# Cross-attention loop of a decoder block: products ahead of the projection in each unit

## The chip, the cores and the metric

The kernel runs on one core of a Trainium2 chip. The metric is the device time of one execution in microseconds; three runs of the kernel before gave 491.06, 491.40 and 491.54 us, a median of 491.4 us.

## What is computed

One post-norm decoder block in fp32, for 16 sequences of 56 tokens of width 128: self-attention with a linear position bias, cross-attention over 1500 context tokens per sequence, and a feed-forward part with 8 experts (top 2) and a shared one. The change touches the cross-attention alone (16 heads of 8 dimensions):

```
q = (Q @ Wq.T + bq).reshape(B, Sq, N_HEADS, HEAD_DIM).transpose(0, 2, 1, 3)
k = (K @ Wk.T + bk).reshape(B, Sk, N_HEADS, HEAD_DIM).transpose(0, 2, 1, 3)
v = (V @ Wv.T + bv).reshape(B, Sk, N_HEADS, HEAD_DIM).transpose(0, 2, 1, 3)
scores = jnp.einsum('bhqd,bhkd->bhqk', q, k) / jnp.sqrt(jnp.asarray(HEAD_DIM, q.dtype))
scores = scores + mask
attn = jax.nn.softmax(scores, axis=-1)
out = jnp.einsum('bhqk,bhkd->bhqd', attn, v)
out = out.transpose(0, 2, 1, 3).reshape(B, Sq, D_MODEL)
return out @ Wo.T + bo
```

## The kernel before, in words

Each engine has its own program, written out by hand, and the engines meet at semaphores. The cross-attention goes over 16 batches (one sequence each); a batch has 6 units of 250 context tokens. TensorE's program is unrolled over all batches; VectorE's, GpSimd's and SyncE's have the first two and the last two batches unrolled and a hardware loop over the others, two batches to a turn (`batches`).

In unit j of batch b, TensorE does three things (`body`, L868 to L905). It waits for the first half of this unit's exponentials and issues the **scores** of the next unit (L795; at j = 5 those of the next batch's unit 0). Then it issues one step of the **projection** of the next batch's context (`project`): at j = 0, 1, 2 a third of K (L662), at j = 3 and 5 a third of V (L671). Last it waits for the second half of the exponentials and issues the **products** of probabilities and values into the output bank (L807). At j = 4 a small matmul, `sum_terms` (L821), stands in the projection's place, and the second third of V follows the products.

All projections and the sum share one PSUM bank (PROJ_BANK), so each waits for `bank_read`, which VectorE raises when it has copied the result before out of it. VectorE works in order: three K copies (L677), the largest |K| (L943) and the terms of a bound (L949), the first V copy (L681), the bound read from the sum (L957), `worst` (L960) and `shift` (L961), then the second and third V copy. The copy of the finished output bank, `evacuate` (L967), opens the next batch's turn:

```python
for n in range(3):
    if n == 1:
        take_bound(b + 1, 1 - u)
    dve.wait_ge(proj_done, 6 * b + 4 + n)
    v_evacuate(nc.vector.tensor_copy, 1 - u, n, PROJ_BANK).then_inc(v_ready, 1)
    dve.wait_ge(v_ready, 3 * b + 1 + n)
    dve.sem_inc(bank_read, 1)
```

`out_free` tells TensorE that the output bank has been copied; the products of unit 0 wait for it. `shift_ready` holds the projection of unit 4 until the bound has been read out of the shared bank. ScalarE makes the exponentials (L932), two halves a unit, and waits for the scores and for `probs_free`, raised by the products. GpSimd spreads q for the batch after next (L687) once the batch's scores are done. SyncE loads the context of the batch after next when its buffer has been projected.

In the last batch nothing is left to project. At j = 0 and 1 the two passes of `gather_a.multiply` (L549) stand in its place, with a reciprocal by VectorE between them, and at j = 4 a small matmul (L893) that counts a check.

Of the kernel before, what the change touches and what calls it, by code (L numbers as in the profile page):

```python
# [41 lines left out]
NKC = SK // KC  # L42
# [14 lines left out]
NU = KT // UT  # L57
# [62 lines left out]
def build(nc, x, x_t, ctx_t, mask, w_t, bias_cols, rows, router_t, experts, b1, b2, constants, out):  # L120
    with ExitStack() as top:
        def sem(name):
            return top.enter_context(nc.semaphore(name))
# [527 lines left out]
        def cross_attention(top_b):  # L651
# [40 lines left out]
            with ExitStack() as st:  # L692
# [16 lines left out]
                v0_ready = sem("early_values")  # L709
                q_own_ready = sem("q_own_ready")  # L710
                proj_done = sem("proj_done")
                bank_read = sem("proj_bank_free")
                k_ready = sem("k_ready")
                v_ready = sem("values_ready")
                kmax_ready = sem("k_max_ready")
                terms_ready = sem("terms_ready")
# [4 lines left out]
                exp_done = sem("exp_done2")  # L721
                probs_free = sem("probs_free")
                out_free = sem("out_bank_free")
# [14 lines left out]
                def score_bank(n):  # L738

                    return 2 * (n % 3)  # L740

                def there(b):
                    return not isinstance(b, int) or b < B

                with nc.Block() as block:
# [42 lines left out]
                    def _(pe):  # L788
                        def scores(u, j):
                            for i in range(UT):  # L790
                                t = UT * j + i
                                for g in range(GROUPS):
                                    rows_ = slice(32 * g, 32 * g + 32)
                                    bank = score_bank(2 * j + g // 2) + g % 2
                                    last = nc.tensor.matmul(  # L795
                                        ps[0:KW, bank, i * GW:(i + 1) * GW], k_t[u][rows_, t * KW:(t + 1) * KW],
                                        q_own[u][rows_, :, :].rearrange("p h s -> p (h s)"), start=True, stop=True)
                            last.then_inc(scores_done, 1)

                        def product(u, j):  # L800
                            for i in range(UT):
                                t = UT * j + i
                                for n in range(2 * GROUPS):
                                    g = n % GROUPS
                                    h, w, at = (HPG * g, 3 * S, 0) if n < GROUPS else (HPG * g + 3, S, 3 * S)

                                    last = nc.tensor.matmul(  # L807
                                        ps[32 * g:32 * g + 32, OUT_BANK, at:at + w],
                                        values[u][0:KW, t, VC * h:VC * h + 32],
                                        probs[j % 2][0:KW, g, i * GW + at:i * GW + at + w],  # L810
                                        start=(t == 0 and n < GROUPS), stop=(t == KT - 1), skip_group_check=True)
                            last.then_inc(probs_free, 1)

                        def unit(multiply, u, n, m):
                            if not isinstance(m, int) or m > 0:
                                pe.wait_ge(bank_read, m)
                            multiply(u, n, PROJ_BANK).then_inc(proj_done, 1)

                        def sum_terms():
                            for g in range(GROUPS):  # L820
                                last = nc.tensor.matmul(ps[32 * g:32 * g + 32, PROJ_BANK, 0:H], ones[:, 0:32], terms[:, :],  # L821
                                                        start=True, stop=True)
                            last.then_inc(bound_done, 1)
# [31 lines left out]
                        def project(b, u, j):  # L855

                            if j == 0:
                                if isinstance(b, int) and b == 0:
                                    pe.wait_ge(q_ready, 2)
                                pe.wait_ge(ctx_in[1 - u], 8 * b + 16 + 8 * u)  # L860
                            if j < 3:
                                unit(k_matmul, 1 - u, j, 6 * b + j)
                            else:
                                if j == 4:
                                    pe.wait_ge(shift_ready, b + 2)
                                unit(v_matmul, 1 - u, j - 3, 6 * b + j)

                        def body(b, u):  # L868
                            for j in range(NU):
                                pe.wait_ge(exp_done, 2 * (NU * b + j) + 1)  # L870
                                if j + 1 < NU:
                                    scores(u, j + 1)
                                elif there(b + 1):
                                    pe.wait_ge(k_ready, 3 * b + 3)
                                    pe.wait_ge(q_own_ready, b + 2)
                                    scores(1 - u, 0)
                                if there(b + 1):
                                    if j == 4:
                                        pe.wait_ge(bank_read, 6 * b + 4)
                                        pe.wait_ge(terms_ready, b + 2)  # L880
                                        sum_terms()
                                    else:
                                        project(b, u, j)
                                elif j == 0:
                                    pe.wait_ge(bank_read, 6 * b)
                                    gather_a.multiply(1, PROJ_BANK)
                                elif j == 1:
                                    pe.wait_ge(gather_a.inv_ready, 1)
                                    gather_a.multiply(0, PROJ_BANK)
                                elif j == 4:  # L890
                                    pe.wait_ge(bad_ready, 2)
                                    pe.wait_ge(gather_a.att_ready, 1)
                                    nc.tensor.matmul(ps[:, PROJ_BANK, 0:2], ones[:, :], bad[:, :],  # L893
                                                     start=True, stop=True).then_inc(counted, 1)
                                if not isinstance(b, int) or b > 0:
                                    if j == 0:
                                        pe.wait_ge(out_free, b)
                                    if j % 2 == 0:
                                        pe.wait_ge(v_ready, 3 * (b - 1) + j // 2 + 1)
                                elif j == 0:  # L900
                                    pe.wait_ge(v0_ready, NKC)
                                pe.wait_ge(exp_done, 2 * (NU * b + j) + 2)
                                product(u, j)
                                if there(b + 1) and j == 4:
                                    project(b, u, j)  # L905

                        for b in range(B):
                            body(b, b % 2)
# [740 lines left out]
```

## Time and profile before

| | |
|---|---|
| median of 3 runs | 491.4 us |
| the profiled execution's own time | 493.25 us |
| span of its profile | 491.5 us |
| mean granted TensorE clock | 0.954 |
| TensorE matmul busy | 447.2 us (91%) |
| ScalarE busy | 268.6 us (55%) |
| VectorE busy | 215.1 us (44%) |
| GpSimd busy | 68.1 us (14%) |

Times in the views are microseconds from the start of the span. PE is TensorE's matmuls, PEld its weight loads, DVE is VectorE, ACT ScalarE, POOL GpSimd. In a timeline, instructions of one line that follow each other on an engine are merged: the row has the first one's start, the time until the last one's end, and the count. An fp32 matmul has two passes in it, so the 8 matmuls of one unit's scores are 16 records. Ends of matmuls are modelled and overlap what follows, so distances are read from start to start. In brackets is the idle time of the engine ahead of the row and what ended it by the profile. The cross-attention loop goes from about 87 to 359 us.

### The profile page before, as it was taken

How to read it: one execution, taken by the hardware profiler on the slowest of the kernel's cores; microseconds unless marked ns; L12 is line 12 of the kernel's file. 1: busy time of each engine (PE TensorE's matmuls, PEld its weight loads, DVE VectorE, ACT ScalarE, POOL GpSimd, SP SyncE). 2: the span in 40 equal slices, each digit the busy share in tenths (PEclk: the TensorE clock that was granted, in tenths of full speed). 3: DMA queues.
4: the chain of work that ended last, by engine and by line, in shares of the span. 5: the costliest groups of instructions: out<-in, count | busy, mean ns of one | idle time of the engine just before them, and what ended most of it. 6: DMA issues, size and time to landing. Idle time of an engine off the chain costs nothing. (4 is left out here: it accounts for less than half of the span.)

```text
span 491.5 us, 17658 instructions
## 1 busy us (share of the span) xinstructions
PE 447.2 (91%) x7905; PEld 338.2 (69%) x7905; DVE 215.1 (44%) x461; ACT 268.6 (55%) x328; POOL 68.1 (14%) x75
## 2 busy tenths in 40 slices
PE   4697786999999999999999999999858999999994
PEld 2265562577767767776777767776536799999994
DVE  2779945344434443444354435443227551112115
ACT  1034443676766767676766767674524832644441
POOL 0957400000000000000000000200014002311100
PEclk9579996799999999999999999999978999999998
DMA  8300001020112011102120121002100002111101
GB/s 248 123 1 2 0 1 65 1 67 10 59 66 67 3 66 67 65 4 65 65 65 4 67 65 62 8 3 88 45 6 3 0 1 87 43 44 44 44 1 37
DMA packets 6955, 21.62 MB, mean 44 GB/s; under 512 B 1001, under 2 KB 3314, under 8 KB 6882
## 3 DMA queue, kind: packets, MB, share of 16 engines
q1 hardware_dynamic: 6882, 20.51, 12.9%
q8 instruction: 63, 1.03, 0.8%
q14 instruction: 10, 0.08, 0.1%
HBM read 20.05 MB, written 0.46 MB: 42 GB/s over the span
## 5 line engine op out<-in xcount | busy, mean ns | idle before, releaser
L932 ACT ACTIVATE probs<-ps,shift 125x896 f32<-125x896 f32 x192 | 183.1, 1004 | 87.1 <-PE ps L795 87.1
L807 PEld LDWEIGHTS ps<-probs,values 125*32 125x32 f32 x3072 | 81.6, 110 | 35.2 <-issue 26.8
L795 PE MATMUL ps<-q_own,k_t 32*125 32x224 f32 x1536 | 101.2, 378 | 1.1 <-ACT probs L932 1.1
L807 PE MATMUL ps<-probs,values 125*32 125x168 f32 (+1 forms) x3072 | 91.9, 260 | 0.9 <-ACT probs L932 0.9
L795 PEld LDWEIGHTS ps<-q_own,k_t 32*125 32x125 f32 x1536 | 66.9, 184 | 11.7 <-issue 3.0
L1467 ACT ACTIVATE hid<-ps,b 128x512 f32<-128x512 f32 (+1 forms) x72 | 43.0, 637 | 47.9 <-PE ps L1384 47.8
L677 DVE TENSOR_SCALAR k_t<-ps,bias 128x500 f32<-128x500 f32 x45 | 33.2, 738 | 77.8 <-PE ps L662 77.8
L1402 PE MATMUL ps<-contexts_or_experts,hid 128*128 128x128 f32 x504 | 59.3, 275 | 2.2 <-DVE acc L1566 1.8
L1402 PEld LDWEIGHTS ps<-contexts_or_experts,hid 128*128 128x128 f32 x504 | 58.4, 192 | 3.2 <-issue 2.0
L671 PE MATMUL ps<-wts,contexts_or_experts 128*32 128x128 f32 (+1 forms) x1536 | 51.4, 275 | 0.0
L1384 PE MATMUL ps<-xt_part,w_part 128*128 128x512 f32 (+1 forms) x216 | 49.4, 379 | 0.3 <-POOL xt_part L1330 0.3
L1566 DVE SCALAR_TENSOR_TENSOR acc<-ps,comb,acc 128x128 f32<-128x128 f32 x63 | 17.9, 344 | 71.6 <-PE ps L1402 71.6
L662 PE MATMUL ps<-contexts_or_experts,wts 128*32 128x500 f32 x360 | 47.9, 604 | 0.0
L681 DVE COPY values<-ps 125x512 f32<-125x512 f32 x45 | 31.0, 689 | 37.3 <-PE ps L671 37.3
L671 PEld LDWEIGHTS ps<-wts,contexts_or_experts 128*32 128x32 f32 (+1 forms) x1536 | 39.0, 109 | 9.7 <-DVEq L1014 4.2
L687 POOL TENSOR_TENSOR q_own<-q_t,const 128x224 f32<-128x224 f32 x16 | 8.9, 562 | 253.6 <-PE ps L795 228.2
L1384 PEld LDWEIGHTS ps<-xt_part,w_part 128*128 128x128 f32 x216 | 39.2, 193 | 4.8 <-POOL xt_part L1330 0.4
L943 DVE TENSOR_REDUCE k_max<-k_t 128x1 f32<-128x1500 f32 x16 | 27.4, 1714 | 2.2
L305 POOL TENSOR_TENSOR k_heads<-k,const 128x896 f32<-128x896 f32 x16 | 26.7, 1689 | 0.0
L443 ACT ACTIVATE sc<-sc 128x896 f32<-128x896 f32 x8 | 7.6, 949 | 30.7 <-DVE sc L506 30.7
L174 POOL TENSOR_TENSOR w_part<-contexts_or_experts,ones 128x512 fp32r<-128x512 f32 x9 | 9.4, 1041 | 95.9 <-DMA contexts_or_experts<-in_experts 54.8
L361 PE MATMUL ps<-k_heads,q_now 128*64 128x448 f32 x64 | 17.6, 681 | 4.0 <-POOL k_heads L305 4.0
(128 smaller groups left out, 300.5 us busy)
## 6 DMA issues: line engine op xcount, KB each, us to landing
contexts_or_experts<-in_ctx_t SPq DMA_DIRECT2D x16, 750.0 KB, 4.3
contexts_or_experts<-in_experts SPq DMA_DIRECT2D x9, 512.0 KB, 3.5
const<-in_constants SPq DMA_DIRECT2D x1, 738.0 KB, 5.3
mask_rows<-in_mask SPq DMA_DIRECT2D x1, 656.2 KB, 10.1
xt<-in_x_t SPq DMA_DIRECT2D x2, 224.0 KB, 3.0
xn<-in_x SPq DMA_DIRECT2D x1, 448.0 KB, 8.0
wts<-in_w_t SPq DMA_DIRECT2D x1, 384.0 KB, 4.7
out<-xn SPq DMA_DIRECT2D x1, 256.0 KB, 2.3
```

The costliest lines, as they stand in the source:

```text
L305: nc.gpsimd.tensor_tensor(k_heads[u][:, b], ks.unsqueeze(1).to_broadcast([P, H, S]), c("head").unsqueeze(2).to_broadcast([P, H, S]), ALU.m ...
L662: last = nc.tensor.matmul(ps[rows_, bank, 0:KC], wts[:, WK2, rows_], ctx_buf[u][:, n * KC:(n + 1) * KC], start=True, stop=True)
L671: last = nc.tensor.matmul(ps[32 * g:z, bank, i * P:(i + 1) * P], ctx_buf[u][:, t * KW + 32 * g:t * KW + z], wts[:, WV2, :], start=True, st ...
L677: return nc.vector.tensor_scalar(k_t[u][:, n * KC:(n + 1) * KC], ps[:, bank, 0:KC], bias[:, BK2:BK2 + 1], None, ALU.add)
L681: return copy(values[u][0:KW, 4 * n:4 * n + 4, 0:H * VC].rearrange("p t (h e) -> p t h e", e=VC)[:, :, :, 0:DH], ps[0:KW, bank, :].rearran ...
L795: last = nc.tensor.matmul(ps[0:KW, bank, i * GW:(i + 1) * GW], k_t[u][rows_, t * KW:(t + 1) * KW], q_own[u][rows_, :, :].rearrange("p h s ...
L807: last = nc.tensor.matmul(ps[32 * g:32 * g + 32, OUT_BANK, at:at + w], values[u][0:KW, t, VC * h:VC * h + 32], probs[j % 2][0:KW, g, i * G ...
L932: nc.scalar.activation(probs[j % 2][0:KW, 2 * half:2 * half + 2, :], ps[0:KW, bank:bank + 2, 0:UT * GW], ACT.Exp, bias=shift[u][0:KW, 0:1] ...
L943: nc.vector.tensor_reduce(k_max[:, :], k_t[u][:, :], AX.X, ALU.max, apply_absolute_value=True).then_inc(kmax_ready, 1)
L1384: last = nc.tensor.matmul(ps[:, f, 0:cols.stop - cols.start], w1_part[r][:, w, f * P:(f + 1) * P], xt_part[:, x_, cols], start=(w + x_ == ...
L1402: last = nc.tensor.matmul(ps[:, 4 + part, (t - a) * P:(t - a + 1) * P], hid[r][:, f, t * P:(t + 1) * P], w_exp[r][:, W2_AT + f * P:W2_AT + ...
L1467: nc.scalar.activation(hid[r][:, f, cols], ps[:, f, 0:cols.stop - cols.start], ACT.Gelu_apprx_tanh, bias=b1_sb[:, FC * e + f:FC * e + f + ...
```

## The change

In every unit the products are moved ahead of the projection: scores, (at j = 4 the sum), products, projection. In the last batch the two gather passes and the small matmul of j = 4 come behind the products as well. The waits go with the matmuls that they guard. No other engine's program is changed.

```diff
@@ body of the tensor engine
                                     scores(1 - u, 0)
+                                if there(b + 1) and j == 4:
+                                    pe.wait_ge(bank_read, 6 * b + 4)
+                                    pe.wait_ge(terms_ready, b + 2)
+                                    sum_terms()
+                                if b > 0:
+                                    if j == 0:
+                                        pe.wait_ge(out_free, b)
+                                    if j % 2 == 0:
+                                        pe.wait_ge(v_ready, 3 * (b - 1) + j // 2 + 1)
+                                elif j == 0:
+                                    pe.wait_ge(v0_ready, NKC)
+                                pe.wait_ge(exp_done, 2 * (NU * b + j) + 2)
+                                product(u, j)
                                 if there(b + 1):
-                                    if j == 4:
-                                        pe.wait_ge(bank_read, 6 * b + 4)
-                                        pe.wait_ge(terms_ready, b + 2)
-                                        sum_terms()
-                                    else:
-                                        project(b, u, j)
+                                    project(b, u, j)
                                 elif j == 0:
                                     pe.wait_ge(bank_read, 6 * b)
                                     gather_a.multiply(1, PROJ_BANK)
...
-                                if not isinstance(b, int) or b > 0:
-                                    if j == 0:
-                                        pe.wait_ge(out_free, b)
-                                    if j % 2 == 0:
-                                        pe.wait_ge(v_ready, 3 * (b - 1) + j // 2 + 1)
-                                elif j == 0:
-                                    pe.wait_ge(v0_ready, NKC)
-                                pe.wait_ge(exp_done, 2 * (NU * b + j) + 2)
-                                product(u, j)
-                                if there(b + 1) and j == 4:
-                                    project(b, u, j)
```

TensorE from the products of unit 5 of batch 0 to the products of unit 0 of batch 1, before (`proj_bank_free` is bank_read, `out_bank_free` is out_free, `exp_done2` is exp_done; L795 scores, L662 K projection, L807 products):

```order
L807 MATMUL ps<-probs_1,values_0 32x168 [waits exp_done2]
L807 MATMUL ps<-probs_1,values_0 32x168 x3
L807 MATMUL ps<-probs_1,values_0 32x56 x4
L807 MATMUL ps<-probs_1,values_0 32x168 x4
L807 MATMUL ps<-probs_1,values_0 32x56 x4
L795 MATMUL ps<-q_own_1,k_t_1 125x224 [waits exp_done2]
L795 MATMUL ps<-q_own_1,k_t_1 125x224 x7
L662 MATMUL ps<-contexts_or_experts,wts 32x500 [waits proj_bank_free,ctx_in_even]
L662 MATMUL ps<-contexts_or_experts,wts 32x500 x3
L807 MATMUL ps<-probs_0,values_1 32x168 [waits exp_done2,values_ready,out_bank_free]
```

The third V projection of batch 0 is not among these rows, as it stands ahead of the products of unit 5. The same place in the changed kernel, from that projection's last matmuls (L671) on:

```order
L671 MATMUL ps<-wts,contexts_or_experts 32x128 x3
L671 MATMUL ps<-wts,contexts_or_experts 29x128
L795 MATMUL ps<-q_own_1,k_t_1 125x224 [waits exp_done2]
L795 MATMUL ps<-q_own_1,k_t_1 125x224 x7
L807 MATMUL ps<-probs_0,values_1 32x168 [waits exp_done2,values_ready,out_bank_free]
L807 MATMUL ps<-probs_0,values_1 32x168 x3
L807 MATMUL ps<-probs_0,values_1 32x56 x4
L807 MATMUL ps<-probs_0,values_1 32x168 x4
L807 MATMUL ps<-probs_0,values_1 32x56 x4
L662 MATMUL ps<-contexts_or_experts,wts 32x500 [waits proj_bank_free,ctx_in_even]
```

The third V projection now stands behind the products of unit 5, and between it and the products that wait for the output bank there are the scores alone; before, there were products, scores and a K projection.

VectorE's order at the turn from one batch to the next, in its loop, is the same in both kernels (rows of the kernel before; L1011, L966 and the ISA row set registers):

```order
L681 COPY values<-ps 125x4x16x8 [waits proj_done]
L1011 REGISTER_ALU [waits values_ready]
L681 COPY values<-ps 125x4x16x8 [waits proj_done]
L966 REGISTER_ALU [waits values_ready]
L967 ISA [waits probs_free]
L967 COPY outs<-ps 128x4x56
L1002 ISA
L677 TENSOR_SCALAR k_t<-ps,bias 128x500 [waits proj_done]
```

Nothing moved here: the copy of the output bank stands behind the third V copy before and after the change.

## Rows read from the trace of the kernel before

**Rows 1.** Busy time by stretch: us, each engine's busy us, PEclk, DMA share, GB/s
```profile
122.00:320.00 198.00, 198.00 (x4961) 144.83 (x4965) 85.31 (x143) 137.58 (x145) 8.79 (x13) 1.00 0.15 50
343.80:345.40 1.60, 0.05 (x4) 0.00 (x0) 1.57 (x1) 1.49 (x2) 0.00 (x0) 1.00 0.19 26
```
**Rows 2.** Timeline of a unit with a K projection: start, us, engine, line
```profile
207.51 1.04 PE L795 MATMUL ps<-q_own,k_t 32*125 32x224 f32 x16
208.48 1.04 PE L662 MATMUL ps<-contexts_or_experts,wts 128*32 128x500 f32 x8
208.62 1.91 ACT L932 ACTIVATE probs<-ps,shift 125x896 f32<-125x896 f32 x2 [0.80 <-PE ps L795]
209.34 0.95 PE L807 MATMUL ps<-probs,values 125*32 125x168 f32 x32
210.22 1.04 PE L795 MATMUL ps<-q_own,k_t 32*125 32x224 f32 x16
```
**Rows 3.** Timeline of units 4 and 5 and the next batch's start
```profile
199.09 1.04 PE L795 MATMUL ps<-q_own,k_t 32*125 32x224 f32 x16
200.06 0.26 PE L821 MATMUL ps<-terms,ones 128*32 128x16 f32 x8
...
200.35 0.56 POOL L687 TENSOR_TENSOR q_own<-q_t,const 128x224 f32<-128x224 f32 x1 [16.02 <-PE ps L795]
...
200.59 0.34 DVE L960 TENSOR_TENSOR worst<-worst,bound 128x1 f32<-128x1 f32 x1
200.86 0.14 DVE L961 TENSOR_SCALAR shift<-bound 128x1 f32<-128x1 f32 x1
...
201.05 1.08 PE L671 MATMUL ps<-wts,contexts_or_experts 128*32 128x128 f32 x32
...
202.06 1.04 PE L795 MATMUL ps<-q_own,k_t 32*125 32x224 f32 x16
202.20 0.69 DVE L681 COPY values<-ps 125x512 f32<-125x512 f32 x1 [1.20 <-PE ps L671]
...
203.03 1.08 PE L671 MATMUL ps<-wts,contexts_or_experts 128*32 128x128 f32 x32
...
204.80 1.04 PE L795 MATMUL ps<-q_own,k_t 32*125 32x224 f32 x16
205.33 0.39 DVE L967 COPY outs<-ps 128x224 f32 x1 [0.47 <-PE ps L807]
```
**Rows 4.** Copies of the output bank: grouped over 100 to 340 us, then two of them
```profile
L967 DVE COPY outs<-ps 128x224 f32 (+1 forms) x15 | 5.9, 392 | 7.8 <-PE ps L807 7.6
...
222.19 0.39 DVE L967 COPY outs<-ps 128x224 f32 x1 [0.75 <-PE ps L807]
...
321.24 0.39 DVE L967 COPY outs<-ps 128x224 f32<-128x224 f32 x1 [0.30 <-PE ps L807]
```
**Rows 5.** Timeline of VectorE from the last K copy to the first V copy
```profile
212.31 0.74 DVE L677 TENSOR_SCALAR k_t<-ps,bias 128x500 f32<-128x500 f32 x1 [1.97 <-PE ps L662]
213.19 1.72 DVE L943 TENSOR_REDUCE k_max<-k_t 128x1 f32<-128x1500 f32 x1
...
215.25 0.68 DVE L681 COPY values<-ps 125x512 f32<-125x512 f32 x1
```
**Rows 6.** Timeline of unit 4 in the last batch that projects
```profile
332.72 0.26 PE L821 MATMUL ps<-terms,ones 128*32 128x16 f32 x8
...
333.25 0.16 DVE L960 TENSOR_TENSOR worst<-worst,bound 128x1 f32<-128x1 f32 x1
...
333.53 0.83 PEld L671 LDWEIGHTS ps<-wts,contexts_or_experts 128*32 128x32 f32 x32
```
**Rows 7.** Waits of the weight loads, 100 to 330 us: total, times, longest
```profile
PEld ps L671 <- DVEq L1014: 3.9, 14, 0.3
PEld ps L671 <- issue: 3.9, 14, 0.3
```
**Rows 8.** DMA issues: count, KB each, us from issue to landing
```profile
contexts_or_experts<-in_ctx_t SPq DMA_DIRECT2D x16, 750.0 KB, 4.3
```

## The prediction

> **What bounds the kernel now.** I read the views in this order: the busy times by stretch, one unit of the cross-attention loop in the timeline, the end of one batch in the timeline, then the waits. In the 198 us from 122 to 320 TensorE is busy for all 198.0, ScalarE for 137.6 and VectorE for 85.3, at the full granted clock of 1.00 (2.4 GHz) [rows 1]. So in this stage any time that TensorE waits is added to the end, and nothing else is.
>
> A unit with a K projection shows why the order inside it has not mattered so far [rows 2]: scores from 207.51, projection from 208.48 (0.97 later), products from 209.34 (0.86), the next scores from 210.22 (0.88), 2.71 us together. ScalarE starts the exponentials 1.11 us after the scores start and needs 1.91 us for two. They end 0.31 us after the next unit's scores begin, and in that unit products do not start before 0.97. So the products may follow the scores at once without waiting for ScalarE; the slack is 0.66 us. The first of the two ends about 2.1 after the scores start, before the scores at 2.71 that wait for it.
>
> **The order itself costs nothing.** All matmuls stay. Unit 4 already runs as the change wants it: scores, the small sum, products, V projection, next scores [rows 3]. From that projection (201.05) to the scores (202.06) are 1.01 us, which is what a unit of the old order spends there within 0.15, and part of it is a first weight load that stands uncovered after a wait. I take 0 per unit. What the change does is move each projection of units 0 to 3 and 5 about 0.88 us later against the scores, and with it all that VectorE does with the result. ctx_buf is asked for by that much later too; its load lands 4.3 us after issue [rows 8] and is wanted a batch (over 16 us) later. POOL's spread of q waits only for scores, which do not move. So two VectorE chains are left.
>
> **Term 1, the output bank at the start of a batch.** Products of unit 0 wait for out_free, that is for VectorE's copy of the output bank (L967). VectorE is in order: that copy stands behind the copy of the last V projection (L681). Until now this projection ran before the products of unit 5, so both copies were over before the bank was wanted. Now it runs after them, straight before the scores of the next unit. When a V projection stands there, its copy starts 0.14 us after those scores (202.06 to 202.20) and ends at 0.14 + 0.69 = 0.83 [rows 3]. Then comes a gap until L967 starts, L967 itself (0.39), and about 0.05 until TensorE sees it (shift ends at 201.00, the projection behind it starts at 201.05) [rows 3]. Products are wanted at 0.97 (202.06 to 203.03, the same distance as any work behind scores) [rows 3]. The wait is 0.83 + gap + 0.39 + 0.05 - 0.97 = 0.30 us + gap.
>
> The gap is measured: over 15 copies VectorE sat idle before L967 for 7.8 us [rows 4]. The single ones are 0.47 (205.33) [rows 3], 0.75 (222.19) and 0.30 (321.24) [rows 4]. The profile puts them down to the products. I don't follow it: every batch brings the same matmuls and copies ahead of it, and the gap still takes several values, 0.75 where VectorE's loop turns around, 0.47 inside it, 0.30 where it has left the loop. That is the time in which VectorE itself steps through registers and the branch, and it stays. Fifteen batches have a predecessor: 15 x 0.30 + 7.8 = **12.3 us**. Bounds: with every gap at 0.15 (half the shortest shown) 15 x 0.45 = 6.8; with 0.14 instead of 0.05 until TensorE sees it (202.89, the end of a V copy, to 203.03, the projection that waits for it [rows 3]) 13.7.
>
> In the last batch the gather's first pass changes places with the products. Its wait for the output bank is one of the 15, and the long wait for the reciprocal behind it is passed on at the same length.
>
> **Term 2, the sum in unit 4.** It needs the V copy of unit 3, which stands behind the largest |K| (1.72 us), which stands behind the last K copy [rows 5]. From the start of that K copy to the end of the V copy pass 215.25 + 0.68 - 212.31 = 3.62 us [rows 5]. In the new order the K copy starts 0.14 after the scores of unit 3 begin (taken from the V copy above), so the bank is free at 3.76, seen at 3.81 to 3.90. The sum is wanted at 2.74 (a V unit: 202.06 to 204.80) + 0.97 = 3.71 [rows 3]. It comes about 0.15 late. Does unit 4 end later? Its projection waits for the shift, 0.99 us behind the sum (200.06 to 201.05) [rows 3], though 0.81 is enough in the last batch that does this (332.72 to 333.53) [rows 6]. The difference is "worst" (L960): 0.34 us while POOL's spread runs until 200.91 [rows 3], and 0.16 with no spread beside it [rows 6]. The spread does not move, so "worst" still ends by about 200.93, and a sum that is 0.15 late finds that wait shorter by as much. I take 0.15 for 2 or 3 batches and next to nothing for the rest: **0.5 us**; bounds 0 and 15 x 0.19 = 2.9.
>
> The Trainium skill, SBUF — State Buffer, "Who interferes with whom", says that a VectorE instruction with two SBUF inputs and a GpSimd one that reads SBUF share a port pair, that the first to issue holds it for its whole instruction and that the other blocks. By that rule "worst" waits for the end of the spread, as the rows show, and term 2 is 0.5; if "worst" were only slow by itself, term 2 would be 15 x 0.15 = 2.3 and the sum 1.8 higher.
>
> **Sum.** The profiled execution took 493.25 us; 493.25 + 12.3 + 0.5 = 506.1. The median of the runs is 491.4, 1.85 lower, so there I expect 491.4 + 12.8 = **504.2 us**; by itself this case reaches from 502.5 to 506. About 0.2% (1 us) is what a measurement can tell from no change.
>
> **Rivals.**
> 1. *The gap was TensorE's after all.* Then L967 follows the V copy at 0.15, and the total is 6.8 + 0.5: 498.7 us. For it: the profile's own label. Against it: the several values of the gap behind the same work. Chance 0.15.
> 2. *Both chains in full*: 13.7 + 2.4, nothing given back by "worst": 507.5 us. Chance 0.10.
> 3. *Faster.* In unit 5 the V projection stands right behind the release of its bank: 14 times the loads of L671 sat idle until VectorE's queue, 3.9 us in all [rows 7]. If those waits were TensorE's, the new order hides them, as products stand in between: 491.4 - 3.9 = 487.5 us. It decides if the wait for the output bank stays under 3.9 / 14 = 0.28 us a batch: L967 would have to start by 0.97 + 0.28 - 0.05 - 0.39 = 0.81 after the scores. Against it: the V copy ahead of it ends at 0.83, and the same 14 idle times, also 3.9 us, stand under "issue" where no release is waited for [rows 7]; the projection starts 0.97 behind the scores with and without it [rows 2, 3]. Chance 0.03.
> 4. *The two terms and that gain cancel* within 1 us: 0.02.
> 5. *TensorE's clock falls in the new waits.* If one unit of 2.71 us a batch then ran at 1.2 GHz, for twice as long, it would cost 15 x 2.71 = 41 us: 545 us. Against it: in the 1.60 us from 343.80 TensorE was busy for 0.05 and the granted clock stayed at 1.00 [rows 1]; the longest new wait is 0.30 + 0.75 = 1.05. Chance 0.02. The Trainium skill, TensorE: Matmul & The Clock Gate, Part 1, says that the clock is gated by how busy TensorE has recently been; that row is where the trace shows it holding.
>
> **How the numbers follow.** The forecast case has the remaining 0.68. From 498.0 to 507.5 lie it, rival 1 and rival 2, 0.93 in all; without rival 1 it would be 0.78, too little. Faster: 0.03. Same: 0.02. Slower: 0.95 (the forecast, rivals 1, 2 and 5).
>
> **What would show it.** In the changed profile the weight loads of L807 should sit idle once a batch for 0.45 to 1.05 us until the output copy, some 12 us in all, and that copy should start 0.45 to 0.75 after the V copy in the loop. Units 1 to 3 should keep 2.71 to 2.75 us, and ScalarE's busy time stay. The loads of the sum (L821) should end their wait by VectorE, 0.1 to 0.2 us later than now, with a shorter wait for the shift behind them. I am wrong if TensorE doesn't wait at unit 0, if a gap of 0.15 stands before the output copy, or if units 1 to 3 change their length.

## The result, and the profile after

| | before | changed |
|---|---|---|
| median of 4 runs | 491.41 us | 504.58 us |
| lowest and highest | 491.06, 491.54 us | 503.83, 510.20 us |
| the profiled execution's own time | 493.25 us | 505.13 us |
| span of its profile | 491.5 us | 502.6 us |
| mean granted TensorE clock | 0.954 | 0.961 |

The changed kernel is slower: ratio 1.0283, 95% interval 1.0247 to 1.032. The forecast was 504.2 us.

In the changed kernel the lines of VectorE and ScalarE stand three lower: L964 is the copy of the output bank, L957 worst, L1011 the release of the shared bank. First the busy time by stretch, the same 198 us as in [rows 1], and an empty piece of it:

```profile
122.00:320.00 198.00, 187.40 (x4676) 128.94 (x4672) 77.70 (x134) 130.11 (x137) 6.16 (x11) 1.00 0.15 49
227.00:227.60 0.60, 0.00 (x0) 0.00 (x0) 0.39 (x1) 0.60 (x1) 0.00 (x0) 1.00 0.62 170
```

TensorE, busy for all 198.0 us before, now leaves 10.6 us empty, at a granted clock of 1.00 as before. From 227.0 to 227.6 it has nothing at all; VectorE's copy of the output bank takes 0.39 us of that piece. The waits of the weight loads from 100 to 350 us (total, times, longest):

```profile
PEld ps L795 <- ACT probs L929: 36.8, 54, 0.8
PEld ps L807 <- DVE outs L964: 16.7, 15, 1.4
...
PEld ps L821 <- DVEq L1011: 6.2, 14, 0.5
```

These are waits of the loads. In the second and third line about 0.28 us of each is the pause that any load behind scores shows (those of L807 at 223.82, which wait for no engine, show it too). The first line is new and the largest, but costs nothing: units 1 and 2, which have it as well, keep their 2.71 us (table below). The second stood in the kernel before with 1.7 us in 6 waits of 0.3 at most, without any delay of the products. The third is the wait for the sum. The groups over 100 to 350 us give the matmuls' own idle time, the gap ahead of the output copy, and worst:

```profile
L807 PE MATMUL ps<-probs,values 125*32 125x168 f32 (+1 forms) x2729 | 83.3, 262 | 11.4 <-DVE outs L964 11.4
...
L964 DVE COPY outs<-ps 128x224 f32 (+1 forms) x15 | 5.9, 392 | 7.9 <-DVE values L681 7.6
...
L957 DVE TENSOR_TENSOR worst<-worst,bound 128x1 f32<-128x1 f32 x14 | 2.3, 162 | 0.5
```

The gap is 7.9 us over 15 copies (7.8 before [rows 4]), and it is now put down to the V copy, as the products ended long before. The timeline of unit 4 (scores at 219.82), unit 5 (222.85) and unit 0 (225.60):

```profile
219.82 1.04 PE L795 MATMUL ps<-q_own,k_t 32*125 32x224 f32 x16
...
220.95 0.26 PE L821 MATMUL ps<-terms,ones 128*32 128x16 f32 x8
...
221.07 0.56 POOL L687 TENSOR_TENSOR q_own<-q_t,const 128x224 f32<-128x224 f32 x1 [16.89 <-PE ps L795]
221.07 0.97 PE L807 MATMUL ps<-probs,values 125*32 125x168 f32 x32
...
221.48 0.16 DVE L957 TENSOR_TENSOR worst<-worst,bound 128x1 f32<-128x1 f32 x1
221.57 0.14 DVE L958 TENSOR_SCALAR shift<-bound 128x1 f32<-128x1 f32 x1
221.79 0.86 PEld L671 LDWEIGHTS ps<-wts,contexts_or_experts 128*32 128x32 f32 x32
221.84 1.09 PE L671 MATMUL ps<-wts,contexts_or_experts 128*32 128x128 f32 x32
...
222.85 1.04 PE L795 MATMUL ps<-q_own,k_t 32*125 32x224 f32 x16
...
225.60 1.04 PE L795 MATMUL ps<-q_own,k_t 32*125 32x224 f32 x16
225.74 0.69 DVE L681 COPY values<-ps 125x512 f32<-125x512 f32 x1 [2.07 <-PE ps L671]
...
227.18 0.39 DVE L964 COPY outs<-ps 128x224 f32 x1 [0.74 <-DVE values L681]
...
227.62 0.97 PE L807 MATMUL ps<-probs,values 125*32 125x168 f32 x32 [0.98 <-DVE outs L964]
```

Here are the terms of the forecast one by one. The V copy starts 0.14 behind the scores of unit 0 and ends at 0.83; the gap is 0.75 (0.74 in its row), the copy 0.39, and products start 0.05 behind its end: 2.02 after the scores instead of 0.97. One batch earlier the same row shows the other gap:

```profile
208.16 1.04 PE L795 MATMUL ps<-q_own,k_t 32*125 32x224 f32 x16
208.30 0.69 DVE L681 COPY values<-ps 125x512 f32<-125x512 f32 x1 [2.06 <-PE ps L671]
...
209.46 0.39 DVE L964 COPY outs<-ps 128x224 f32 x1 [0.47 <-DVE values L681]
...
209.90 0.97 PE L807 MATMUL ps<-probs,values 125*32 125x168 f32 x32 [0.71 <-DVE outs L964]
```

Products start at 1.74, 0.77 late.

To compare kernels I measure units from start to start of the scores (the starts of L795 in each trace). A unit is named by the products in it, and its first matmuls are the scores of the next unit. Between the two traces of the changed kernel the length of a given unit of a given batch differs by about 0.01 us, far less than whole runs do. Single units stand out in some traces, by up to 0.36 us (unit 5 of batch 10 in e2 and e8, unit 0 of batch 11 in e5); why is not known. Means over batches 1 to 14, in us:

| kernel | unit 0 | 1 | 2 | 3 | 4 | 5 | the 14 batches |
|---|---|---|---|---|---|---|---|
| before | 2.711 | 2.711 | 2.712 | 2.744 | 2.943 | 2.744 | 231.90 |
| changed | 3.571 | 2.711 | 2.711 | 2.747 | 3.031 | 2.747 | 245.26 |
| e7 changed again | 3.570 | 2.711 | 2.711 | 2.747 | 3.031 | 2.747 | 245.25 |
| e1 output copy first | 2.711 | 2.711 | 2.711 | 2.747 | 3.031 | 2.747 | 233.22 |
| e2 unit 0 undone | 2.840 | 2.712 | 2.711 | 2.747 | 3.030 | 2.773 | 235.38 |
| e6 unit 5 undone | 2.837 | 2.711 | 2.711 | 2.747 | 3.032 | 2.749 | 235.03 |
| e5 VectorE unrolled | 3.191 | 2.711 | 2.711 | 2.747 | 2.956 | 2.747 | 238.89 |
| e3 unit 2 undone | 3.569 | 2.711 | 2.734 | 2.747 | 2.945 | 2.752 | 244.40 |
| e4, e9 before, later spread | 2.711 | 2.711 | 2.711 | 2.744 | 2.810 | 2.744 | 230.04 |
| e8 new order, chains away | 2.712 | 2.711 | 2.734 | 2.746 | 2.846 | 2.766 | 231.21 |

The change adds 13.36 us to these 14 batches: 0.860 x 14 = 12.0 in unit 0, 0.088 x 14 = 1.2 in unit 4, and 0.003 for each V projection, 0.1. Unit 0 of the last batch adds 0.46 more (5.50 to 5.96 us). That makes 13.8 us, where the medians are 13.2 apart. In each run below, e1 apart, the difference from the kernel before that the unit lengths and the last batch give lies inside the interval of the whole times.

### The profile page after: what moved, and what is told of

It reads as the page before. It is cut to its first block and busy times, and to the rows that moved or that the text cites. A ratio compares the mean times of both kernels' runs of the same rounds, so it can differ in the third digit from the quotient of the medians.

```text
span 502.6 us, 17658 instructions
## 1 busy us (share of the span) xinstructions
PE 445.4 (89%) x7905; PEld 327.3 (65%) x7905; DVE 211.5 (42%) x461; ACT 268.9 (54%) x328; POOL 69.0 (14%) x75
## 3 DMA queue, kind: packets, MB, share of 16 engines
q1 hardware_dynamic: 6882, 20.51, 12.5%
q8 instruction: 63, 1.03, 0.8%
## 5 line engine op out<-in xcount | busy, mean ns | idle before, releaser
L807 PE MATMUL ps<-probs,values 125*32 125x168 f32 (+1 forms) x3072 | 94.2, 263 | 12.3 <-DVE outs L964 11.4
L807 PEld LDWEIGHTS ps<-probs,values 125*32 125x32 f32 x3072 | 76.1, 110 | 40.5 <-issue 18.2
L795 PE MATMUL ps<-q_own,k_t 32*125 32x224 f32 x1536 | 101.2, 378 | 1.1 <-ACT probs L929 1.1
L795 PEld LDWEIGHTS ps<-q_own,k_t 32*125 32x125 f32 x1536 | 66.9, 184 | 50.1 <-ACT probs L929 41.8
L671 PE MATMUL ps<-wts,contexts_or_experts 128*32 128x128 f32 (+1 forms) x1536 | 50.9, 273 | 0.0
L1381 PE MATMUL ps<-xt_part,w_part 128*128 128x512 f32 (+1 forms) x216 | 47.9, 371 | 1.4 <-POOL w_part L176 1.1
L662 PE MATMUL ps<-contexts_or_experts,wts 128*32 128x500 f32 x360 | 46.1, 583 | 0.0
L671 PEld LDWEIGHTS ps<-wts,contexts_or_experts 128*32 128x32 f32 (+1 forms) x1536 | 40.5, 109 | 0.1
```

What stands on the lines that cost most here:

```text
L662: last = nc.tensor.matmul(ps[rows_, bank, 0:KC], wts[:, WK2, rows_], ctx_buf[u][:, n * KC:(n + 1) * KC], start=True, stop=True)
L671: last = nc.tensor.matmul(ps[32 * g:z, bank, i * P:(i + 1) * P], ctx_buf[u][:, t * KW + 32 * g:t * KW + z], wts[:, WV2, :], start=True, st ...
L795: last = nc.tensor.matmul(ps[0:KW, bank, i * GW:(i + 1) * GW], k_t[u][rows_, t * KW:(t + 1) * KW], q_own[u][rows_, :, :].rearrange("p h s ...
L807: last = nc.tensor.matmul(ps[32 * g:32 * g + 32, OUT_BANK, at:at + w], values[u][0:KW, t, VC * h:VC * h + 32], probs[j % 2][0:KW, g, i * G ...
L1381: last = nc.tensor.matmul(ps[:, f, 0:cols.stop - cols.start], w1_part[r][:, w, f * P:(f + 1) * P], xt_part[:, x_, cols], start=(w + x_ == ...
```

## Experiments

**e1: the output copy ahead of the third V copy.** The changed kernel, with

```diff
 def body(b, u):
-    if not isinstance(b, int) or b > 0:
-        evacuate(b - 1, 1 - u)
...
         take_bound(b + 1, 1 - u)
+    if n == 2:
+        evacuate(b, u)
     dve.wait_ge(proj_done, 6 * b + 4 + n)
```

> The changed kernel, but VectorE copies the output bank ahead of the third V copy instead of behind it. Theory (the output copy is late because it stands behind the V copy of a projection that now runs after the last products): the output bank is free long before unit 0 wants it, the weight loads of L807 no longer wait for the output copy, unit 0 of every batch is back at 2.71 us, and the time falls by the 12.5 us that unit 0 shows over its old length: 504.6 - 12.5 = 492.1 us, still about 1 us over the kernel before from unit 4. Rival (the new order of the matmuls is itself slower): it stays at 504.6 us, with the excess spread over all units.

Measured: 495.90 us against 493.20 for the kernel before on that chip, ratio 1.0069 (1.0037 to 1.0101). Unit 0 is back at 2.711 us. Its timeline, from the output copy on:

```profile
202.34 0.39 DVE L964 COPY outs<-ps 128x224 f32 x1 [1.30 <-PE ps L807]
202.96 1.04 PE L795 MATMUL ps<-q_own,k_t 32*125 32x224 f32 x16
203.10 0.69 DVE L681 COPY values<-ps 125x512 f32<-125x512 f32 x1 [0.37 <-PE ps L671]
203.93 0.97 PE L807 MATMUL ps<-probs,values 125*32 125x168 f32 x32
```

The bank is free 0.2 us before the scores, and products start 0.97 behind them. The matmuls have the new order and lose nothing in unit 0, so the wait came from the place of the output copy in VectorE's order. The batches explain 1.3 us of the 2.7 between the medians, nearly all of it in unit 4; the interval begins at 1.8 us. The trace's span, 491.4 us, is that of the kernel before, so where the rest of the difference of the medians comes from stays open.

**e2 and e6: one unit undone.** The changed kernel, with the projection ahead of the products in unit 0 alone (e2) or in unit 5 alone (e6):

```diff
+    if there(b + 1) and j in (0,):
+        project(b, u, j)
...
     product(u, j)
     if there(b + 1):
-        project(b, u, j)
+        if j not in (0,):
+            project(b, u, j)
```

> The changed kernel, with the projection ahead of the products again in unit 0 alone. Theory: the products of unit 0 are then wanted at 0.97 + 0.86 = 1.83 us after the scores; the output copy is seen at 0.83 + gap + 0.39 + 0.05, which is 1.74 with a gap of 0.47 (no wait) and 2.02 with 0.75 (0.19 us, six batches, 1.1 us in all): 504.6 - 12.5 + 1.1 = 493.2 us. Rival (the output copy is waited for because VectorE is short of time, so the wait moves along): over 500 us.

> The changed kernel, with the projection ahead of the products again in unit 5 alone; unit 0 keeps the new order. Theory (the V copy ahead of the output copy is what is late): that V copy ends 0.06 us after the scores of unit 0 begin, the output copy is seen at 0.06 + gap + 0.39 + 0.05, which is 0.97 with a gap of 0.47 (no wait) and 1.25 with 0.75 (0.28 us, six batches, 1.7 us in all): 504.6 - 12.5 + 1.7 = 493.8 us. Rival (products straight behind the scores of unit 0 are too early for any output copy): most of the 12.5 us stays, over 500 us.

Measured: e2 499.66 us against 493.20, ratio 1.0121 (1.0069 to 1.0173); e6 495.50 against 491.49, ratio 1.0093 (1.0063 to 1.0122). Either unit alone takes most of the wait away: unit 0 falls from 3.571 to 2.840 and 2.837. In e6 the timeline of a batch with the long gap:

```profile
186.72 0.69 DVE L681 COPY values<-ps 125x512 f32<-125x512 f32 x1 [1.29 <-PE ps L671]
187.35 1.04 PE L795 MATMUL ps<-q_own,k_t 32*125 32x224 f32 x16
188.16 0.39 DVE L967 COPY outs<-ps 128x224 f32 x1 [0.75 <-PE ps L807]
188.60 0.97 PE L807 MATMUL ps<-probs,values 125*32 125x168 f32 x32 [0.22 <-DVE outs L967]
```

Products start at 1.25 where 0.97 was wanted, the 0.28 us expected; with the short gap unit 0 is 2.71 us. So unit 0 of e6 went as expected, 0.126 x 14 = 1.8 us against 1.7. The 14 batches take 3.1 us more than in the kernel before, the other 1.3 of it in unit 4 and the V units; the medians are 4.0 apart. e2 cost more than expected, 0.129 x 14 = 1.8 us in unit 0 instead of 1.1, for a wait that I had not counted. Its 14 batches and the last one explain 3.9 us of the 6.5 between the medians, and the interval begins at 3.4. A batch of e2 with the short gap:

```profile
210.88 1.04 PE L795 MATMUL ps<-q_own,k_t 32*125 32x224 f32 x16
211.02 0.69 DVE L681 COPY values<-ps 125x512 f32<-125x512 f32 x1 [2.06 <-PE ps L671]
211.91 1.04 PE L662 MATMUL ps<-contexts_or_experts,wts 128*32 128x500 f32 x8
212.18 0.39 DVE L967 COPY outs<-ps 128x224 f32 x1 [0.47 <-DVE values L681]
212.75 0.98 PE L807 MATMUL ps<-probs,values 125*32 125x168 f32 x32
```

The K projection starts 1.03 behind the scores, not 0.97: it needs the shared bank, which the V copy that ended at 211.71 has just left. And the last batch, which has no projection to put back, keeps its 0.46 us in e2.

**e5: VectorE without its loop.** The changed kernel, with

```diff
-batches(dve, body)
+for b in range(B):
+    body(b, b % 2)
```

> The changed kernel, with VectorE's loop over the batches unrolled, so that no register is set and no branch taken between the V copy and the output copy. Theory (the gap of 0.30 to 0.79 us ahead of the output copy is VectorE's own stepping through registers and the branch): every gap is 0.15 us, unit 0 waits 0.45 us in all 15 batches, 6.8 us in place of 12.5: 504.6 - 5.7 = 498.9 us. Rival (the gap is a wait for TensorE, or belongs to the copy): the gaps and the time stay, 504.6 us.

Measured: 499.43 us against 491.49, ratio 1.0194 (1.0148 to 1.024). The group of output copies over 100 to 350 us, and one of them in the timeline:

```profile
L964 DVE COPY outs<-ps 128x224 f32<-128x224 f32 x15 | 5.9, 392 | 2.5 <-DVE values L681 0.5
...
188.37 1.04 PE L795 MATMUL ps<-q_own,k_t 32*125 32x224 f32 x16
188.51 0.69 DVE L681 COPY values<-ps 125x512 f32<-125x512 f32 x1 [2.05 <-PE ps L671]
189.35 0.39 DVE L964 COPY outs<-ps 128x224 f32<-128x224 f32 x1
189.79 0.97 PE L807 MATMUL ps<-probs,values 125*32 125x168 f32 x32 [0.39 <-DVE outs L964]
```

The gaps fall from 7.9 to 2.5 us over 15 copies, 0.15 each but for one of 0.50, and products start 1.42 behind the scores, 0.45 late. The gap was VectorE's registers and branch, not a wait for TensorE. Against e7, the changed kernel on the same chip, the median is 6.0 us lower. Unit 0 has 5.3 us of it in the 14 batches and unit 4 another 1.1, which was not expected: without the loop's registers the sum in unit 4 comes 1.03 us after the scores instead of 1.13 to 1.16.

**e3: unit 2 undone.** As e2, with (2,) in place of (0,).

> The changed kernel, with the projection ahead of the products again in unit 2 alone, so that the last K copy comes 0.88 us earlier. Theory (the sum in unit 4 is late because of the chain K copy, largest K, V copy): the loads of L821 stop waiting for VectorE and unit 4 goes back from 3.05 to 2.97 us; 503.4 to 503.8 us, unit 0 unchanged with its 12.5 us. Rival (unit 4 is longer for another reason): unit 4 stays at 3.05 and the time at 504.6 us.

Measured: 506.36 us against 493.20, ratio 1.0278 (1.0237 to 1.032). Unit 4 goes from 3.031 to 2.945, the length before the change, unit 2 grows by 0.023, and unit 0 keeps its wait. The sum in a batch of e3:

```profile
204.32 0.26 PE L821 MATMUL ps<-terms,ones 128*32 128x16 f32 x8
204.61 0.56 POOL L687 TENSOR_TENSOR q_own<-q_t,const 128x224 f32<-128x224 f32 x1 [17.11 <-PE ps L795]
...
204.85 0.34 DVE L960 TENSOR_TENSOR worst<-worst,bound 128x1 f32<-128x1 f32 x1
205.30 1.08 PE L671 MATMUL ps<-wts,contexts_or_experts 128*32 128x128 f32 x32
```

With the sum in time, worst starts 0.24 us into the spread and takes 0.34 again; in the changed kernel it started 0.41 into it and took 0.16. Both end just behind the spread (205.19 against 205.17, 221.64 against 221.63). So the sum was late by the chain K copy, largest |K|, V copy. The whole time can't show a change of 0.9 us here.

**e4 and e9: the kernel before, spread of q one unit later.**

```diff
-pool.wait_ge(scores_done, NU * b + NU)
+pool.wait_ge(scores_done, NU * b + NU + 1)
```

> The kernel before, with GpSimd's spread of q held back by one unit, so that it runs in unit 5 and not beside the bound, worst and shift of unit 4. Theory (worst takes 0.34 us in place of 0.16 because it can't run beside the spread): worst takes 0.16 us in all batches, the projection of unit 4 starts 0.85 us after the sum and unit 4 falls from 2.97 to about 2.83 us in 12 batches: 491.4 - 1.6 = 489.8 us. Rival (worst is slow in the hardware loop by itself): worst stays at 0.34 us and the time at 491.4 us.

> The kernel before with the later spread once more, beside the run above on the same chip. Theory: 1.9 us less in the 14 batches than the kernel before, 489.5 to 490 us against 491.4, ratio about 0.996. Rival (the gain of the first run was the chip's scatter): ratio 1.000.

Measured: e4 490.04 us against 493.20, ratio 0.9937 (0.9904 to 0.997); e9 490.08 against 492.33, ratio 0.9947 (0.9927 to 0.9967). Unit 4 of e4:

```profile
216.85 1.04 PE L795 MATMUL ps<-q_own,k_t 32*125 32x224 f32 x16
217.82 0.25 PE L821 MATMUL ps<-terms,ones 128*32 128x16 f32 x8
...
218.35 0.16 DVE L960 TENSOR_TENSOR worst<-worst,bound 128x1 f32<-128x1 f32 x1
...
218.68 1.06 PE L671 MATMUL ps<-wts,contexts_or_experts 128*32 128x128 f32 x32
...
220.92 0.56 POOL L687 TENSOR_TENSOR q_own<-q_t,const 128x224 f32<-128x224 f32 x1 [15.87 <-PE ps L795]
```

Without the spread beside it worst takes 0.16 us, and the projection starts 0.86 behind the sum. Unit 4 falls from 2.943 to 2.810, 1.86 us over the 14 batches in both runs. This version is faster than both kernels, by about 0.5% against the kernel before.

**e8: the new order with both chains out of the way.** The changes of e1, e3 and e4 together on the changed kernel.

> The changed order with both chains taken out of TensorE's way: the output copy ahead of the third V copy, the projection of unit 2 ahead of its products, the spread of q one unit later. Theory (the order of products and projection is worth nothing by itself): unit 0 takes 2.71, units 1 to 3 2.71 to 2.75 and unit 4 about 2.81 us, as in the kernel before with the later spread; the 14 batches from 1 to 14 take 230 us and the whole 489.5 to 490.5 us on a chip where the kernel before takes 491.4. Rival (products straight behind the scores have a price or a gain of their own): a unit other than 0 and 4 differs by over 0.05 us, which is 4 us or more over the loop.

Measured: 491.31 us against 492.33, ratio 0.9977 (0.996 to 0.9994), behind e9 on the same chip. Unit 0 is at 2.712, but the batches take 231.21 us, 1.17 more than in e4 and e9. Of it, 0.036 a batch is in unit 4 and 0.023 in unit 2: its projection alone is back ahead of the products, so it follows that of unit 1 more closely and waits for the shared bank (0.99 behind the scores). In the changed kernel and in e1 unit 2 takes 2.711. One projection of batch 10 that took 0.27 us longer makes most of unit 5's 0.022. No unit is shorter than in the old order. So the order by itself gains nothing; the theory's zero is 0.04 too low for unit 4.

**e7: the changed kernel again.**

> The changed kernel once more, as it is, for the spread of its runs: four runs gave 503.8 to 510.2 us and the granted clock of the longest was 0.949 against 0.961 to 0.969. Theory: 504 to 505 us in most runs, and one over 508 us only where the mean clock is below 0.955, from stretches at the lower clock level. Rival (the new waits let the clock fall inside the loop as a rule): most runs over 506 us, with stretches at the lower level inside the loop.

Measured: 505.45 us (504.14 to 507.95) against 491.49, ratio 1.0293 (1.0265 to 1.032). The busy times of its trace from 100 to 350 us:

```profile
100.00:350.00 250.00, 237.31 (x5948) 164.65 (x5944) 99.71 (x171) 164.27 (x173) 9.34 (x14) 1.00 0.14 44
```

The granted clock is 1.00 through the loop, and the batches take 245.25 us, as in the first trace. In neither trace do the new waits bring the clock down. The rest of the theory did not hold: only two of the six runs lie between 504 and 505 us. No run passed 508 us, but the longest, 507.95, has the highest mean clock, 0.972, and that of 507.06 has 0.962, so the mean clock does not tell which runs are longer.

## Why the prediction came out as it did

**Term 1 held.** The wait of unit 0 was forecast as 0.30 us + gap, 12.3 us in all. Measured: 12.0 us in batches 1 to 14 and 0.46 in the last. Single waits came as worked out: 0.77 with the gap of 0.47, 1.05 with 0.75, 0.61 in batch 14 with 0.30, 0.46 in batches 1 and 15. e1, e2 and e6 show that the V copy ahead of the output copy makes the wait, and e5 shows that the gap is VectorE's own.

**Term 2 was mis-sized.** It was to be 0.5 us and measured 1.2: not 0.15 in 2 or 3 batches and next to nothing in the others, but 0.08 to 0.12 in each of the 14. The sum came late as worked out, by 0.06 in batches 1 and 14 and by 0.16 to 0.18 between them (220.95 is 0.16 behind 219.82 + 0.97). The step that failed is "a sum that is 0.15 late finds that wait shorter by as much". I took the distance that is enough from sum to projection, 0.81, from the row of the weight loads (333.53); they are issued ahead of their matmuls. The first matmul of that projection stands 0.85 behind the sum of [rows 6]:

```profile
333.57 1.06 PE L671 MATMUL ps<-wts,contexts_or_experts 128*32 128x128 f32 x32
```

In the changed kernel it stands 0.89 behind the sum (220.95 to 221.84), although the shift ended at 221.71. The loads of the projection at 221.79 have no idle time ahead of them: TensorE's own products between sum and projection, which start 0.12 behind the sum instead of 0.08, were the bound. So the wait for the shift, 0.99 before, could give back 0.10 of the 0.16.

**How close the number was is partly luck.** By unit lengths the change adds 13.8 us, 1.0 more than the 12.8 of the forecast; 0.7 of that is term 2. The median came within 0.4 us of 504.2 because the medians lie only 13.2 apart, and the four runs behind one of them reach from 503.83 to 510.20 us.

**The order itself** was taken as 0. V units are 0.003 longer, and e8 puts about 0.04 a batch on unit 4. Nothing was gained.

**What makes "worst" long.** In most batches of the kernel before and of e3 it starts 0.24 us into the spread and takes 0.34; in most of e5 it starts 0.30 into it and takes 0.28; beside a spread it always ends 0.01 to 0.03 us behind the spread. With the spread moved away it takes 0.16 (e4). In the changed kernel it takes 0.16 too, as it starts so late that this brings it to the end of the spread by itself. The Trainium skill, SBUF — State Buffer, "Who interferes with whom", says that a VectorE instruction with two SBUF inputs contends with a GpSimd one that reads SBUF; the ends in the kernel before, e3 and e5 agree with that. Term 2 lies between the 0.5 and the 2.3 that the prediction gave for the rule and against it, so its size alone would not have told which holds; e4 does.

**The rivals.** 1 (the gap was TensorE's): excluded by the gap's 7.9 us in the changed kernel and by e5. 2 (both chains in full): TensorE saw the output copy 0.05 behind its end, not 0.14, and unit 4 lost 1.2 us, not 2.4. 3 (faster by the bank wait of unit 5): in the changed kernel unit 5 has products between scores and projection and is not shorter, 2.747 against 2.744; that wait cost nothing before. 4 (the terms cancel): unit 0 alone adds 12.0 us. 5 (the clock): 1.00 through the loop in both traces of the changed kernel.

## What to carry to other kernels

When one engine is full and work is reordered on it, look at the engines that serve it in order: a copy that nobody waited for can come to stand ahead of one that somebody does. Here moving a projection by 0.88 us cost 12.5 us, because VectorE's order was left as it was; moving one copy (e1) gave back all of unit 0's part in the loop. And a small instruction that takes twice as long in some batches as in others is worth a look at what runs beside it: moving GpSimd's spread by one unit was the only gain found.

## What was not expected

Whole runs scatter by more than the loop does. For the same code ahead of the loop, unit 1 of batch 0 has its scores at 84.05 us in e7's trace and at 91.33 in e2's. Busy times of the first 84 us, e2 and then e7:

```profile
0.00:84.00 84.00, 58.93 (x554) 35.69 (x554) 55.54 (x98) 25.88 (x43) 34.27 (x38) 0.85 0.18 55
```

```profile
0.00:84.00 84.00, 55.38 (x583) 34.02 (x583) 58.36 (x108) 28.44 (x47) 35.17 (x40) 0.91 0.20 64
```

The granted clock of that stretch is 0.85 and 0.91, and e2 has done 554 matmul records in it where e7 has done 583. The clock alone doesn't account for it: the trace of the kernel before shows 0.86 there, and has these scores at 86.91. In the loop both show 1.00. So an effect inside the loop is read better from unit lengths than from medians of a few runs. Why the kernel before ran at 491.06 to 491.54 us in the four runs of the result and at 489.62 to 496.50 in the 23 beside e1 to e4, on another chip, was not tried.
